# The order of two TensorE steps in the attention: expanding the factors and turning the next rows

**Profile.** The page is one execution under the profiler, slowest core; times in us unless marked ns, Lnnn a source line. Parts: engine busy times, 40 slices in busy tenths (PEclk is TensorE's granted clock), DMA queues, the critical chain, the costliest instruction groups (busy, mean ns, idle before and its releaser), DMA issues.

```text
span 776.7 us, 16791 instructions
## 1 busy us (share of the span) xinstructions
PE 738.2 (95%) x5290; PEld 643.0 (83%) x5290; DVE 411.8 (53%) x1506; ACT 345.5 (44%) x862; POOL 351.0 (45%) x415
## 2 busy tenths in 40 slices
PE   5997999999979999999998989999999999999996
PEld 3876888888858888888877779999999999999764
DVE  0334565656544677777764634544444444444486
ACT  0001453534532444444445256666666666666200
POOL 1006521212000177777777726666666656666200
PEclk8999899999979999999999999999999999999998
DMA  5889923232200022222222366576785655553597
GB/s 180 251 242 259 271 77 100 82 93 85 70 1 1 1 83 93 88 88 88 87 89 102 133 214 188 172 238 191 229 255 176 202 165 173 167 174 118 225 416 262
DMA packets 77946, 119.00 MB, mean 153 GB/s; under 512 B 13084, under 2 KB 61221, under 8 KB 77862
## 3 DMA queue, kind: packets, MB, share of 16 engines
q1 hardware_dynamic: 33968, 58.17, 23.3%
q10 hardware_dynamic: 30166, 29.55, 13.4%
q0 software_dynamic: 13728, 30.24, 11.0%
HBM read 126.20 MB, written 54.92 MB: 233 GB/s over the span
## 4 chain that ended last, share of the span: by engine, by line
PE 59%; issue 12%; POOL 11%; DMA 10%; DVE 4%; ACT 2%; SPq 1%; ACTq 1%; POOLq 0%; DVEq 0%
PE bank L763 55%; POOL y_tok L542 10%; DMA W<-y_tok 4%; DMA y_tok<-W 4%; PE bank L1072 1%; PE bank L918 1%; POOL x_slots L519 1%; DMA W<-in_patches 1%; DMA W<-in_b_tok 1%; PE bank L802 1%; DMA W<-in_cls 1%; ACT W L734 0%; DVE W L1536 0%; ACTq L742 0%; SPq L345 0%
## 5 line engine op out<-in xcount | busy, mean ns | idle before, releaser
L763 PE MATMUL bank<-W 128*128 128x128 f32 (+13 forms) x4799 | 713.2, 324 | 23.7 <-DMA W<-y_tok 5.0
L763 PEld LDWEIGHTS bank<-W 128*128 128x128 f32 (+9 forms) x4799 | 602.6, 175 | 112.6 <-issue 22.0
L542 POOL DMA_INDIRECT y_tok<-W x174 | 170.9, 982 | 109.0 <-issue 83.9
L519 POOL DMA_INDIRECT x_slots<-W x114 | 114.7, 1006 | 42.8 <-issue 31.8
L734 ACT ACTIVATE W<-bank,W 128x256 f32<-128x256 f32 x174 | 82.6, 475 | 90.8 <-PE bank L763 71.3
L1485 DVE TENSOR_TENSOR W<-bank,W 128x128 f32<-128x128 f32 x174 | 50.7, 292 | 136.3 <-ACT W L726 135.7
L1072 PE MATMUL bank<-W 128*128 128x128 f32 x348 | 66.4, 273 | 1.8 <-ACT W L708 1.2
L720 ACT ACTIVATE W<-bank 128x256 f32<-128x256 f32 x174 | 66.8, 385 | 1.4 <-PE bank L1072 1.3
L1205 DVE TENSOR_TENSOR W<-bank,W 111x444 f32<-111x444 f32 x88 | 48.3, 611 | 12.0 <-PE bank L763 12.0
L651 ACT ACTIVATE W<-bank,W 114x256 f32<-114x256 f32 (+3 forms) x60 | 27.4, 458 | 60.7 <-PE bank L763 60.6
L497 POOL TENSOR_TENSOR W<-W 111x256 f32<-111x256 f32 x22 | 15.8, 717 | 84.0 <-DVE W L1151 84.0
(11 more groups left out here) (152 smaller groups left out, 489.1 us busy)
## 6 DMA issues: line engine op xcount, KB each, us to landing
W<-in_moe SPq DMA_DIRECT2D x174, 384.0 KB
W<-x_slots ACTq DMA_DIRECT2D x166, 137.0 KB
W<-y_tok SPq DMA_DIRECT2D x18, 768.0 KB, 10.6
x_slots<-W SPq DMA_DIRECT2D x1, 8768.0 KB, 33.7
W<-in_patches SPq DMA_DIRECT2D x20, 333.0 KB, 6.5
y_tok<-W POOLq DMA_INDIRECT x174
x_rows<-W SPq DMA_DIRECT2D x22, 111.0 KB
h_rows<-W SPq DMA_DIRECT2D x22, 111.0 KB
```

The costliest lines, as they stand in the source:

```text
L519: pool.indirect_dma_start(x_slots, bass.IndirectOffsetOnAxis(ap=slot_i[0:n, t, k:k + 1], axis=0), x[0:n, t, :], None, bounds_check=NE * CA ...
L542: pool.indirect_dma_start(y_tok, bass.IndirectOffsetOnAxis(ap=idx_y[:, b // 2 % EXTRA, b % 2:b % 2 + 1], axis=0), ys[b % YRING], None, bou ...
L763: return pe.matmul(out_, lhsT, rhs, start=start, stop=stop)
```

**Starting point.**

| what | before |
|---|---|
| time, median of 3 runs | 776.81 us (776.65 to 776.88) |
| the profiled execution's own time | 778.56 us |
| its span in the profile | 776.7 us |
| TensorE matmuls, busy | 738.2 us (95%) |
| VectorE, busy | 411.8 us (53%) |
| ScalarE, busy | 345.5 us (44%) |
| GpSimd, busy | 351.0 us (45%) |
| mean granted TensorE clock | 0.982 |

**Task.**

```python
scores = jnp.einsum('bhnd,bhmd->bhnm', q, k) * hd ** (-0.5)
ret = jnp.einsum('bhnm,bhmd->bhnd', scores * Dmat, v)
ret = ret.transpose(0, 2, 1, 3)
mu = jnp.mean(ret, axis=-1, keepdims=True)
var = jnp.mean((ret - mu) ** 2, axis=-1, keepdims=True)
gn = ((ret - mu) / jnp.sqrt(var + EPS)).reshape(B, S, D) * gn_w + gn_b
gate = jax.nn.silu(xn @ wg + bg)
h = gate * gn @ wo + bo
```

**Change tried.** In TensorE's program of one pipeline step, the turn of the normed rows of pair p+2 is issued ahead of the expansion of the factors of pair p-1, and so the expansion stands directly in front of the first scores of pair p+1. The two steps themselves, their waits and their signals are as before.

```diff
             def stage2(p):
                 if live(p):
                     scores(p, 0)
...
                 if live(p - 1):
                     turn_factors(p - 1)
                 if live(p + 1):
                     values(p + 1)
+                if live(p + 2):
+                    turn_norm(p + 2)
                 if live(p - 1):
                     expand_factors(p - 1)
-                if live(p + 2):
-                    turn_norm(p + 2)
```

**Effect.** The kernel now needs 0.59% less time.

The changed kernel takes 772.44 us (median of 7 runs, 770.37 to 778.15) against 776.88 us (776.36 to 781.68): ratio 0.9941, 95% interval 0.9917 to 0.9964, so 4.4 us faster (by the interval 2.8 to 6.4 us). The profiled execution of the changed kernel took 778.15 us, the longest of the seven; its span is 775.7 us at a mean granted clock of 0.979. Single executions of both kernels scatter by some 8 us, so the spans of two profiles don't show the gain; the stages inside them do.

The account below looks back on a forecast made before the run. The prediction took TensorE to bound the kernel in the attention stage. Holes of about 0.15 and 0.11 to 0.14 us, 0.27 a place, times eight gave 2.2 us saved: 774.6 us, range 773.0 to 776.7.

Parts of the forecast that it names:

- TensorE bounds the attention: Attention, one pair's 12.75 us: TensorE busy throughout at granted clock 1.00, VectorE 8.00, ScalarE 5.63; only TensorE's own stream counts.
- Three holes between the weight loads today, one afterwards, in eight places: TensorE's borders between values, expansion, turn and scores, p = 1 to 8: one of three load holes stays after the swap.
- 0.27 us a place, 2.2 us in all: Holes saved in TensorE's loads: about 0.15 us for the first, 0.11 to 0.14 for the other, times eight places.
- The waits don't bite: Turn's wait for ScalarE's gate read ends before TensorE arrives; VectorE's product starts some 0.5 us later, inside 0.94 us idle.
- The rival, that the hole only moves between expansion and scores: First score shares the expansion's array rows, so nothing is won; time stays 776.7 us; chance of within 0.2%: 0.31.
- Nothing else changes (774.6 us, not below 773.0): Whole kernel: only the eight places' holes, 2.2 us, counted as gain; predicted 774.6 us, range 773.0 to 776.7.

**Why the prediction was right in its cause and too small in its size.**

The kernel became faster because two of three borders between TensorE steps of 128 or 111 array rows (the values, the turn of the normed rows) and steps of 32 rows (the expansion of the factors, the scores) are gone in eight pairs. A pair takes 12.41 us in place of 12.75, and 8 x 0.34 = 2.7 us, of a measured gain of 4.4; the cause of the other 1.7 is not shown. That the borders are the cause of the 2.7 is shown from two sides: with the expansion's operands padded by zero rows to 128, in the old order, a pair's time fell to the same 12.41 us and the kernel took 774.88 us against 777.75; with both steps cut in halves and interleaved, five borders, a pair's time rose to 13.07 us and the kernel took 780.33.

The Trainium skill, "TensorEngine Tiling (Array Packing)", Key Properties, says that changing the tiling mode, and not just the tile, drains TensorE. The trace agrees: a border costs 0.16 to 0.17 us on the mean in this stretch, and steps of 128 and of 111 rows have none between them.

Point by point:

- *TensorE bounds the attention.* Right. It is busy for 12.41 of 12.41 us after, as for 12.75 of 12.75 before, at a granted clock of 1.00. The stretch that the prediction reads from 160.47 us on begins at the turn, and not at the first score; its length is a pair's time all the same.
- *Three holes between the weight loads today, one afterwards, in eight places.* Right, hole by hole: none between values and turn (0.03 us between their loads), 0.14 us between turn and expansion, none between expansion and scores.
- *0.27 us a place, 2.2 us in all.* Mis-sized. Two borders are worth 0.34 us. The prediction took 0.15 us for the one and 0.11 to 0.14 for the other from the gaps between weight loads; by the difference of a pair's time before and after they are worth 0.17 each. TensorE's matmuls before show what the gap between loads leaves out: the first matmul of the expansion starts 0.31 us behind the last of the values, which follow one another at 0.22, and the second starts 0.20 us behind the first, where the next ones follow at 0.11. So this border cost some 0.09 us ahead of its first matmul and as much behind it.
- *The waits don't bite.* Right, though closer than it sounds: of the 0.94 us that VectorE sat idle ahead of the next masking of the scores, the prediction saw 0.5 used up; 0.23 us are left.
- *The rival, that the hole only moves between expansion and scores.* It did not happen: both use 32 rows, and their 24 loads take 1.53 us together, where 8 and 16 of them took 0.96 and 0.66 us apart.
- *Nothing else changes (774.6 us, not below 773.0).* This step failed: the sum held the holes of eight places alone and put the rest of the kernel at nothing, and the kernel took 772.44 us. The measured gain is 4.4 us, and 4.5 in a second set of runs (773.12 against 777.62), 1.7 to 1.8 more than the borders give, though the intervals reach down to 2.8 and 2.9 us. In both profiles of the changed kernel the attention from the first turn of the factors to the first output product takes 116.0 us, against 120.2 and 120.3 before: 2.7 us of borders and 1.5 us at its end, where the clock holds behind a wait of 1.09 us; in the kernel before, it drops to 1.2 GHz there, and the same 64 matmuls take 6.29 us in place of 4.73. The prediction summed at one clock, 1.00, and left out that a stretch with waits behind the changed one may be granted another clock.

What stays open is whether those 1.5 us are the same that are missing in the time. With two unread matmuls added in that wait, in the old order, the clock stayed up there in the one profile and the attention took 1.5 us less, but the kernel then took 779.33 us against 777.86, with a median clock of 0.977 over the execution against 0.984. So a gain at one wait does not settle what follows. The stages that the change doesn't touch scatter by as much as is missing: over nine profiles of the seven kernels it is 196.4 to 200.4 us from the first to the last output product, where the clock fell in five of them near 400 to 410 us, and 352.3 to 355.5 us behind that. That the changed kernel met such losses less often in its unprofiled executions is a rival that no run here excludes. Nor is the order enough for the better clock: with the changed order and padded operands together the 64 matmuls took 6.29 us again. Why the clock holds in the changed kernel, and whether another change of a few microseconds ahead of it would keep that, the runs don't show. The padded kernel in the old order, which has the pairs' gain and not the better clock, took 2.9 us less than before: that is the part to count on.

**What to carry to other kernels.**

Where TensorE is fully busy, the order of independent steps has a price of its own: put steps of few array rows (32 here) next to each other, apart from the tall ones (111 and 128), or pad a short contraction with zero rows to the height of its neighbours; either was worth 0.34 us a pair here for two borders saved. Size it from the time of a repeated stretch in two versions, one of them with more borders, and not from the gaps between weight loads. And a stretch with waits behind the change may differ in the granted clock by more than half of what the change itself wins (1.5 us beside 2.7 here), so read the stages, not only the two spans.

**What the runs showed of the hardware that was not expected.**

- A border between 32-row matmuls and taller ones costs evenly: a pair takes 12.41, 12.75 and 13.07 us with one, three and five of them between its values and the next scores. Zero rows cost nothing that shows here: with the 32-row expansion padded to 128 rows in the old order a pair takes the same 12.41 us as with the order changed.
- Behind a wait of 1.09 us, when TensorE was fully busy again, the clock fell to its lower level in some profiles and in others not: in both profiles of the changed kernel it held, and the 64 matmuls took 4.73 us; in five others (the old order twice, both padded ones, the one with both steps in halves) it fell, and they took 6.28 to 6.36 us.
- The unchanged kernel's single executions scatter between 773.72 and 781.52 us in one set, with mean clocks from 0.991 to 0.978.
